# Latent attention: eight pairs of heads in straight line, and a pair's last outputs moved into the next pair

## The diff under test

The loop becomes straight code for eight pairs, and every address and semaphore count is a constant. Nothing is made for a ninth pair: in the last pair the eight rotations, the 18 steps of scores with their maxima, and the two turned maxima fall away, and so do the zero weights for it. A pair's last outputs, which stood behind its step 35, are made in step 0 of the next pair, and the sum that follows is made in step 2. GpSimd copies a pair's values after the second rotation and not after the first.

```diff
-        SUM = {7: 0, 13: 1, 25: 2}
+        SUM = {2: (-1, 3), 7: (0, 0), 13: (0, 1), 25: (0, 2)}
...
+        def unit_after(pair, t):
+            if t == 0:
+                return (pair - 1, len(units) - 1) if pair >= 1 else None
+            return next(((pair, u) for u, (g, js) in enumerate(units) if js[-1] == t - 1), None)
+
+        def rope_after(pair, t):
+            return t // 4 if t % 4 == 0 and t < 4 * NR and pair + 1 < PAIRS else None
+
+        def turn_at(pair, t):
+            p, g = TURN.get(t, (PAIRS, 0))
+            return (pair + p, g) if pair + p < PAIRS else None
+
+        def sum_at(pair, t):
+            p, g = SUM.get(t, (-PAIRS, 0))
+            return (pair + p, g) if pair + p >= 0 else None
+
+        def scores_at(pair, t):
+            ahead, y = divmod(t + AHEAD, NI)
+            return (pair + ahead, y) if pair + ahead < PAIRS else None
...
-            with pe.Fori(0, PAIRS // 2) as two:
-                for b in range(2):
-                    pair = two * 2 + b
...
-                    for t in range(NI):
-                        keyed(pair, b, t)
-                        if rope_at(t) is not None:
-                            bank_free(t)
-                            rope(pair + 1, rope_at(t))
-                        if t in TURN:
-                            bank_free(t, 1)
-                            maxima_turned(pair + TURN[t][0], TURN[t][1])
-                        if t in SUM:
-                            bank_free(t, 1)
-                            summed(pair, SUM[t])
-                        if unit_after(t) is not None:
-                            outputs(pair, b, unit_after(t))
-                        ahead, y = divmod(t + AHEAD, NI)
-                        scores(pair + ahead, b ^ ahead, y, two + (b + ahead) // 2)
-                    outputs(pair, b, len(units) - 1)
-                    bank_free(NI)
-                    summed(pair, G - 1)
...
+            for pair in range(PAIRS):
+                for t in range(NI):
+                    keyed(pair, t)
+                    if rope_after(pair, t) is not None:
+                        bank_free(pair, t)
+                        rope(pair + 1, rope_after(pair, t))
+                    if turn_at(pair, t) is not None:
+                        bank_free(pair, t, 1)
+                        maxima_turned(*turn_at(pair, t))
+                    if sum_at(pair, t) is not None:
+                        bank_free(pair, t, 1)
+                        summed(*sum_at(pair, t))
+                    if unit_after(pair, t) is not None:
+                        outputs(*unit_after(pair, t))
+                    if scores_at(pair, t) is not None:
+                        scores(*scores_at(pair, t))
+            outputs(PAIRS - 1, len(units) - 1)
+            bank_free(PAIRS - 1, NI)
+            summed(PAIRS - 1, G - 1)
```

More of the change, by code:

```diff
@@ L919, in latent_attention @@
         wl_o = sb("wl_o", [P, P])
-        wr = {"q": sb("wr_q", [QR, PAIRS + 2, P]), "k": sb("wr_k", [P, PAIRS + 2, P])}
+        wr = {"q": sb("wr_q", [QR, PAIRS, P]), "k": sb("wr_k", [P, PAIRS, P])}
         ws = {n: sb("ws_" + n, [t.shape[0], P]) for n, t in wr.items()}
@@ L937, in latent_attention @@
         rb = sb("rb", [P, 2, GT])
-        vall = sb("vall", [P, TILES, HEADS + 2, VW])
+        vall = sb("vall", [P, TILES, HEADS, VW])
         vp = sb("vp", [P, 2, 2, TILES, 32])
@@ L963, in latent_attention @@
         WS, VS = len(wr), 2
-        WZ = 8
+        WZ = 6
         block = st.enter_context(nc.Block())
@@ L988, in latent_attention, with score_bank @@
                  for js in [(2 * u, 2 * u + 1) for u in range(2 * g)] + [(4 * g,), (4 * g + 1, 4 * g + 2)]]
-        def unit_after(t):
-            return next((u for u, (g, js) in enumerate(units) if js[-1] == t - 1), None)
+        def unit_after(pair, t):
[13 more added lines that the diff above has]
+            return (pair + ahead, y) if pair + ahead < PAIRS else None
+        def score_bank(pair, y):
+            return (4, 0, 2)[y % 3] if pair == 0 and y < AHEAD else 4
         def last_unit(u):
             return u + 1 == len(units) or units[u + 1][0] != units[u][0]
-        def rope_at(t):
-            return t // 4 if t % 4 == 0 and t < 4 * NR else None
         @block.sync
@@ L1013, in _ @@
                 for h in range(2):
-                    sp.dma_start(wr[n][:, 0:PAIRS, 64 * h:64 * h + RD], src[:, :, h, :]).then_inc(z["wl_in"], 16)
+                    sp.dma_start(wr[n][:, :, 64 * h:64 * h + RD], src[:, :, h, :]).then_inc(z["wl_in"], 16)
                     for lo in (0, hf):
                         at = 64 * h + RD + lo
-                        sp.dma_start(wr[n][:, 0:PAIRS, at:at + hf], src[:, :, h, hf - lo:RD - lo]).then_inc(z["wl_in"], 16)
+                        sp.dma_start(wr[n][:, :, at:at + hf], src[:, :, h, hf - lo:RD - lo]).then_inc(z["wl_in"], 16)
             sp.wait_ge(z["qd_copied"], G)
             sp.wait_ge(z["kd_copied"], G)
-            for pair in range(PAIRS + 1):
+            for pair in range(PAIRS):
                 if pair >= 2:
@@ L1025, in _ @@
                     for h in range(2):
-                        sp.dma_start(dst[64 * h + RD + 1:64 * h + QS, pair % 2, :], src[(2 * pair + h) % HEADS * CD:((2 * pair + h) % HEADS + 1) * CD, :]).then_inc(z[f"qk_rows_{pair % 2}"], 16)
+                        sp.dma_start(dst[64 * h + RD + 1:64 * h + QS, pair % 2, :], src[(2 * pair + h) * CD:(2 * pair + h + 1) * CD, :]).then_inc(z[f"qk_rows_{pair % 2}"], 16)
         @block.gpsimd
         def _(pool):
-            fills = [(t[:, PAIRS:PAIRS + 2, :], 0.0) for t in wr.values()] + [(mean_kv[:, :], 1.0 / KR)]
-            fills += [(kT[:, :, :], 1.0), (qT[:, :, :], 0.0), (vall[:, :, :, :], 1.0), (vp[:, :, :, :, :], 0.0), (rpm[:, :, :, :, :], -3.0e38)]
+            fills = [(mean_kv[:, :], 1.0 / KR), (kT[:, :, :], 1.0), (qT[:, :, :], 0.0), (vall[:, :, :, :], 1.0), (vp[:, :, :, :, :], 0.0), (rpm[:, :, :, :, :], -3.0e38)]
             def fill(n):
@@ L1035, in fill @@
                 pool.wait_ge(z["wl_zero"], n + 1)
-            for n in range(3):
-                fill(n)
+            fill(0)
             for n in range(1, G + 2):
@@ L1046, in _ @@
                     nc.gpsimd.tensor_tensor(lrs[:, :], lms[:, :], neg_half[:, 0:GT // P], ALU.pow).then_inc(z["lat_pow"], 1)
-                fill(n + 2)
+                fill(n)
             pool.wait_ge(z["wl_in"], WL)
@@ L1053, in pair_weights @@
                 for m, n in enumerate(wr):
-                    copy_on_pool(nc, ws[n][:, :], wr[n][:, bass.ds(pair, 1), :].rearrange("p a c -> p (a c)"),
+                    copy_on_pool(nc, ws[n][:, :], wr[n][:, pair, :],
                                  zeros[0:wr[n].shape[0], :]).then_inc(z["ws_ready"], 1)
@@ L1059, in pair_values @@
                 for h in range(2):
-                    nc.gpsimd.tensor_tensor(vp[:, b, h, :, 0:VW], vall[:, :, bass.ds(pair * 2 + h, 1), :].rearrange("p t a d -> p t (a d)"),
+                    nc.gpsimd.tensor_tensor(vp[:, b, h, :, 0:VW], vall[:, :, pair * 2 + h, :],
                                             zeros[:, 0:VW].unsqueeze(1).to_broadcast([P, TILES, VW]), ALU.add).then_inc(z["vp_ready"], 1)
@@ L1078, in _ @@
             pair_weights(1)
-            with pool.Fori(0, PAIRS // 2) as two:
-                for b in range(2):
[L1081 to L1086, removed]
+            for pair in range(1, PAIRS):
+                for j in range(NR):
+                    turned(pair, pair % 2, j)
+                    if j == 1:
+                        pair_values(pair, pair % 2)
+                if pair + 1 < PAIRS:
+                    pool.wait_ge(z["a_ready"], (pair + 1) * NR)
+                    pair_weights(pair + 1)
         @block.tensor
@@ L1093, in latents @@
                     pe.wait_ge(z["wl_in"], WL)
-                    pe.wait_ge(z["wl_zero"], 3)
+                    pe.wait_ge(z["wl_zero"], 1)
                 else:
@@ L1155, in heads_rows, with scores @@
                 return slice(64 * h, 64 * h + QS)
-            def early_bank(y):
-                return (4, 0, 2)[y % 3]
-            def scores(pair, b, y, twos):
+            def scores(pair, y):
                 g, kind = s_items[y][0:2]
-                early = isinstance(pair, int)
-                bank = early_bank(y) if early else 4
+                b, bank, early = pair % 2, score_bank(pair, y), pair == 0 and y < AHEAD
                 if y == first[g]:
@@ L1167, in scores @@
                 if y == 0:
-                    pe.wait_ge(z[f"qk_rows_{b}"], 64 * (twos + 1))
-                    if not isinstance(pair, int):
+                    pe.wait_ge(z[f"qk_rows_{b}"], 64 * (pair // 2 + 1))
+                    if pair >= 1:
                         pe.wait_ge(z["rows_cleared"], 2 * pair)
@@ L1200, in maxima_turned, with keyed @@
                 mm.then_inc(z["m_ready"], 1)
-            def keyed(pair, b, t):
+            def keyed(pair, t):
```

(49 more changed lines are left out.)

## The program it belongs to

```python
kv_c = x @ W_kv
kv_c = kv_c * rsqrt(mean(kv_c * kv_c, -1) + EPS) * g_kv
q_c = x @ W_q
k_content = heads(kv_c @ W_kdec, 8);  v = heads(kv_c @ W_vdec, 8)
q_content = heads(q_c @ W_qdec, 8)
k_rope = rope(heads(x @ W_krope, 32)); q_rope = rope(heads(q_c @ W_qrope, 32))
q = concat([q_content, q_rope], -1);  k = concat([k_content, k_rope], -1)
scores = einsum('bhqd,bhkd->bhqk', q, k) / sqrt(40)
scores = where(causal, scores, -inf)
out = einsum('bhqk,bhkd->bhqd', softmax(scores), v)
return out @ W_o
```

## Baseline

| what | value |
|---|---|
| time, median of 3 runs | 5265.4 us (5253.43 to 5268.99) |
| the profiled execution: its time, its span | 5250.07 us, 5247.9 us |
| TensorE matmul busy over the span | 4961.6 us (95%) |
| VectorE busy | 3839.2 us (73%) |
| ScalarE busy | 3594.2 us (68%) |
| GpSimd busy | 3597.6 us (69%) |
| mean granted TensorE clock, full speed as 1 | 0.951 |

### Its profile

One profiled execution on the slowest core, in us unless ns is written; L12 is line 12 of the kernel. 1 busy time (PEld: TensorE's weight loads), 2 busy tenths in 40 slices (PEclk: granted clock), 3 DMA queues, 4 the chain that ended last, 5 costly groups with the idle time before them and its releaser, 6 DMA issues. The chain is left out here.

```text
span 5247.9 us, 143424 instructions
## 1 busy us (share of the span) xinstructions
PE 4961.6 (95%) x46348; PEld 3103.1 (59%) x46348; DVE 3839.2 (73%) x8399; ACT 3594.2 (68%) x10738; POOL 3597.6 (69%) x4498
## 2 busy tenths in 40 slices
PE   7999999999999997899999997999999999999998
PEld 4666666666666663344444443666666666666665
DVE  5888878888788882455555555888878888788885
ACT  4888888888888882133333332888878878788785
POOL 6988888888888882211111123988888888888884
PEclk8999999999999996598988898999999999999998
DMA  2122122221212211000000001122121221212211
GB/s 74 47 58 52 45 60 50 56 54 47 58 49 60 50 47 20 5 3 3 3 3 3 3 3 48 48 51 59 45 60 48 53 56 44 60 48 56 53 45 34
DMA packets 296849, 217.73 MB, mean 41 GB/s; under 512 B 82028, under 2 KB 293608, under 8 KB 295144
## 3 DMA queue, kind: packets, MB, share of 16 engines
q1 hardware_dynamic: 296072, 208.01, 15.8%
HBM read 40.83 MB, written 1.05 MB: 8 GB/s over the span
## 5 line engine op out<-in xcount | busy, mean ns | idle before, releaser
L541 POOL TENSOR_TENSOR inv<-ssm,neg_half 128x8 f32<-128x8 f32 x768 | 1364.3, 1776 | 119.8 <-DVE ssm L860 55.3
L555 POOL TENSOR_TENSOR rot<-t 128x256 f32<-128x256 f32 x1536 | 1124.6, 752 | 335.8 <-DVE t L849 267.2
L732 ACT ACTIVATE prob<-ps,nmx,inv 128x96 f32<-128x96 f32 x3072 | 1288.1, 434 | 55.7 <-DVE nmx L846 44.0
L628 PE MATMUL ps<-w_qkv,xs 128*128 128x512 f32 x1536 | 874.3, 652 | 59.1 <-issue 28.8
L1361 ACT ACTIVATE ptl<-ps_l 128x1024 f32<-128x1024 f32 (+1 forms) x288 | 281.2, 977 | 707.9 <-PE ps_l L1222 560.3
L835 DVE TENSOR_REDUCE mx<-ps 128x4 f32<-128x384 f32 x768 | 424.5, 553 | 385.6 <-PE ps L655 382.9
L732 ACT ACTIVATION_READ_ACCUMULATOR prob<-ps,nmx,inv 128x1 f32 x3072 | 632.1, 206 | 0.0
L725 ACT COPY vt<-ps 128x256 f32<-128x256 f32 x768 | 286.4, 373 | 470.3 <-PE ps L666 458.7
L819 DVE TENSOR_TENSOR t<-ps,tab_s 128x256 f32<-128x256 f32 x1536 | 573.1, 412 | 36.2 <-issue 28.4
L827 DVE TENSOR_TENSOR prob<-prob,rec 128x384 f32<-128x384 f32 x768 | 562.6, 732 | 26.4
L716 ACT ACTIVATE sq<-ps 128x512 f32<-128x512 f32 x768 | 472.9, 616 | 109.1 <-PE ps L628 107.4
(11 more groups left out here) (192 smaller groups left out, 8291.2 us busy)
## 6 DMA issues: line engine op xcount, KB each, us to landing
vs<-vt SPq DMA_DIRECT2D x768, 96.0 KB, 2.2
vs<-vt SPq DMA_DIRECT2D x768, 64.0 KB, 2.0
vs<-vt SPq DMA_DIRECT2D x768, 32.0 KB, 1.8
xs<-x_a SPq DMA_DIRECT2D x384, 32.0 KB, 1.9
w_qkv<-in_L_ffn_Wqkv SPq DMA_DIRECT2D x48, 256.0 KB, 3.8
w_qkv<-in_L_ffn_Wqkv SPq DMA_DIRECT2D x48, 128.0 KB, 3.1
w_o<-in_L_ffn_Wo SPq DMA_DIRECT2D x12, 512.0 KB, 4.1
w<-in_L_ffn_W SPq DMA_DIRECT2D x12, 341.0 KB
```

What stands on the lines that cost most here:

```text
L541: nc.gpsimd.tensor_tensor(inv[:, n % 4], ssm[:, n % 2], neg_half[:, 0:2 * HU], ALU.pow).then_inc(z["inv_ready"], 1)
L555: nc.gpsimd.tensor_tensor(rot[:, n % 4, half[w]], t1[:, n % 2, half[w]], t2[:, n % 2, half[w]], ALU.add).then_inc(z["rotated_" + w], 1)
L628: pe.matmul(ps[:, j % 2, :], xs[:, j // UT % 2, :], w_qkv[:, 0:2, u * 256:(u + 1) * 256], start=True, stop=True).then_inc(z["qk_ready"], 1)
L732: e = nc.scalar.activation(prob[:, n % 2, h, :], scores[:, h % 2, h // 2, :], ACT.Exp, scale=inv[:, n % 4, h:h + 1], bias=nmx[:, n % 2, h: ...
```

## Forecast, written ahead of the run

TensorE was taken to set the walk's pace, busy 27 to 29 of every 30 us. Pair ends 12.7, clock 36 and ninth pair 32 us sum to 81 us off, so about 5185 us, range 5150 to 5225 us.

## Timing with the edit

The kernel now needs 1.5% less time.

The changed kernel takes 5178.9 us (median of 4 runs, 5162.74 to 5193.97) against 5263.81 us (4 runs, 5253.43 to 5268.99): ratio 0.9848, 95% interval 0.9819 to 0.9877. That is 85 us less by the medians, 80 us by the ratio. The profiled execution took 5162.74 us, with a span of 5160.7 us.

The account below looks back on a forecast made before the run.

Parts of the forecast that it names:

- The clock: Behind the three loop returns: 15.3 us of clock lost each, against 3.3 us at other ends; 36 us come off.
- The ninth pair: Work dropped from the last pair: 21.6 us of score steps, 8.4 us of rotations, about 2.5 us of turned maxima; 32 us.
- ScalarE's exponential: Last pair's steps without next-pair scores: the exponential, 0.98 us, stays below TensorE's remaining work of about 1.46 us a step.
- The pair ends: Seven inner ends: copy waits of 0.68 us and three return stands of 2.63 us vanish, covered by other matmuls; 12.7 us.
- The way to slower: All seven ends lose 15.3 us of clock, last pair's second half runs at half clock; about 5290 us; slower 0.02.

## Looking back

### Why the prediction was right

It said 5185 us and 5178.9 us was measured; its sum of 81 us stands against 85. **The main cause is the loop's return.** At each of the three returns TensorE stood 2.6 to 3 us with nothing to issue, and behind each the clock went from 2.4 to 1.2 GHz for about 30 us. Writing the loop out, and nothing else (the straight kernel), took 5234.24 us against 5267.3: a ratio of 0.9923 (0.9898 to 0.9949), which is 41 us, or 33 us by the medians. Stands of 2.1 us put into that straight kernel at the same three places brought the time of before back: 5273.7 us, 1.0002 (0.9988 to 1.0016). The second cause, nearly as large, is the ninth pair, 30 us by the traces and by the ratios, 37 us by the medians. Point by point:

- *The clock: a return costs 12 us more of clock than an end without one, and the three returns come down to such ends, 36 us.* Right in mechanism; that the size came out so near was partly luck. The 12 us set 60 us around a return against 30 us around an end without one. Over the same stretch, from a pair's last sum to the next pair's third, the kernel before shows less (length, five engines' busy time, granted clock, DMA; without and with a return):

```profile
2315.61:2404.52 88.91, 84.33 (x542) 38.16 (x543) 48.57 (x64) 30.33 (x31) 16.06 (x14) 0.88 0.01 2
2438.45:2534.00 95.55, 88.73 (x542) 40.11 (x542) 48.57 (x64) 31.55 (x32) 16.05 (x14) 0.84 0.01 2
```

  On the mean the three stretches with a return took 95.7 us and the four without 88.0: 7.8 us more, 2.8 of it standing, so 5 us of clock a return, and 15 us in all if the returns only came down to those ends. They came down further: putting three stands back into the straight kernel cost 41.6 us, 6.3 of it standing, which is 11.8 us of clock each. After the change the walk became 82.7 us shorter in the traces; without the ninth pair (29.8), the three stands (8.3) and seven pair ends at 1.7 us (12.0) some 32.6 us are left for the clock. But not all of it came from the returns: the prediction's sum gave the ends without a return nothing, and two of the three stretches without a return among the first six became 7.7 and 8.0 us shorter, only 1.7 of it by the moved outputs. The low spells also fall differently from one execution to the next: the straight kernel has one of 28 us behind pair 1's end, and the changed kernel with the outputs put back at the pair's end, which has the same steps there, has none. The Trainium skill's page "TensorE: Matmul & The Clock Gate" (Part 1) names two states of this clock's gate, 1.2 and 2.4 GHz; the windows of 5 us in the last section, with 0.50 and 1.00 and in-between values only where the level changes, agree.
- *The ninth pair: 18 steps at 1.2 us, eight rotations and two turned maxima, 32 us.* Right; 29.8 us by the traces: the last pair's stretch up to step 25 took 97.55 us, a full pair at the same clock 113.95 us, which is 16.4 us; and behind step 25 the walk took 20.5 us and not 33.9, 13.4 us. The runs give 30.5 us by the ratios, between straight kernels with and without a ninth pair (0.9923 and 0.9865), and 37 us by the medians.
- *ScalarE's exponential stays below TensorE's 1.46 us in the thinned steps.* This step was a little off. In the last pair's second half, after, TensorE waits for ScalarE every second step, which takes part of the expected gain back:

```profile
3096.86 1.99 PE L1236 MATMUL ps_l<-qT,kT 41*128 41x512 f32 x8
3099.11 1.06 PE L1251 MATMUL ps_l<-ptl,vp 128*32 128x512 f32 x8 [0.27 <-ACT ptl L1374]
3100.11 1.99 PE L1236 MATMUL ps_l<-qT,kT 41*128 41x512 f32 x8
```

  Two steps take 3.25 us (3096.86 to 3100.11), where I had counted twice 1.46.
- *The pair ends: seven waits of 0.68 us and three stands of 2.63 us, 12.7 us, and other matmuls cover the moved waits.* Too small, 20.3 us in the traces: 8.3 us of standing and 1.7 us a pair, a stretch at full clock of 115.66 us in the straight kernel with the outputs at the pair's end against 113.95 us with them moved. TensorE's waits in the walk, kernel before (for whom, us in total, times, longest),

```profile
PE ps_l L1210 <- issue: 8.3, 3, 3.0
PE ps_l L1265 <- ACT osb L1365: 5.5, 8, 0.7
```

  and after:

```profile
PE ps_l L1280 <- ACT osb L1378: 0.8, 1, 0.8
```

  The prediction counted the copy's wait alone. In the changed kernel with the outputs put back at the pair's end, two more waits stand in the next pair's first steps, both for VectorE's maxima:

```profile
2687.13 0.93 PE L1203 MATMUL ps_l<-kT,qT 41*128 41x128 f32 x8 [0.48 <-DVE rpm L1457]
...
2689.18 0.92 PE L1203 MATMUL ps_l<-kT,qT 41*128 41x384 f32 x4 [0.48 <-DVE rpm L1460]
...
2691.47 1.07 PE L1251 MATMUL ps_l<-ptl,vp 128*32 128x256 f32 x12 [0.52 <-ACT ptl L1374]
```

  With the outputs and the sum in those steps both are gone: 0.78 us of the copy's wait, at full clock, and twice 0.48 make the 1.7 us. The wait for an exponential in step 3 stays, 0.52 us here and 0.63 us in the changed kernel. ScalarE, in order, clears the next pair's two rows there (3.84 us for both, from 2676.43 in the changed kernel), and the exponential behind them is late.
- *The way to slower, every end losing the clock and a last pair at half clock,* did not come: the last pair's stretch has a clock of 1.00. Its price was also summed too low: four ends without a return at 12 us are 48 us, not some 35. The low clock that is left in the changed kernel lies mostly in spells of 14 to 17 us: at a pair's start (2446 to 2460), in mid-pair (2825 to 2839, 2944 to 2958) and in a pair's second half (2753 to 2771). The runs don't say what sets those spells off, and they differ between kernels that share these steps.

What the moved outputs alone are worth in time, 9 us by the ratios (0.9865 with them put back at the pair's end, 0.9848 with them moved; the intervals overlap) and 18 us by the medians (5196.89 and 5178.9 us), is not settled by the times; 12 us is a reading of single stretches in the traces. Nor do single traces settle the share of the returns: the straight kernel's traced walk is 13 us shorter than that of the kernel before (897.4 against 910.5 us), where the times say 33 to 41 us, since the three pairs with a return in them are 30.3 us shorter and the others 17.1 us longer.

### What to carry to other kernels

Where TensorE sets the pace, a stand of two or three microseconds may cost several times its length (here 2.1 us cost 14 us, and 2.3 us in another order of the work 8 to 12 us), since what comes behind it runs at half clock: look at the granted clock in the 30 us behind every loop return and stage end, and not at the idle time alone. Writing out a loop of few rounds is worth trying if the profile shows idle time called "issue" at the return and a lower clock after it. A pipeline that prepares the next item in a loop also prepares one too many, and its price can be read beforehand from the rows of a step.

### What the runs showed of the hardware

The half clock outlasted the stand by far, though TensorE had no idle time at all in it. Windows of 5 us, kernel before, around a return (length, TensorE busy, clock, DMA):

```profile
2435.00:2440.00 5.00, 3.20 (x24) 1.00 0.29 56
2440.00:2445.00 5.00, 2.85 (x19) 0.60 0.02 3
2445.00:2450.00 5.00, 5.00 (x24) 0.50 0.00 0
...
2465.00:2470.00 5.00, 5.00 (x12) 0.50 0.00 0
2470.00:2475.00 5.00, 4.55 (x32) 0.83 0.00 0
2475.00:2480.00 5.00, 4.98 (x40) 1.00 0.00 0
```

TensorE was busy 5.00 of 5 us from 2445 on, and the clock came back only behind 2470. In the changed kernel with stands of 2.3 us ahead of pairs 2, 4 and 6 it first came back 9 us behind the one at 2681. What decides how long it lasts was not tried.

The return itself costs more than a branch: the Trainium skill's page "Advanced Engine Details and Errata" (Control Flow Timing) gives about 51 ns for an unconditional one. The traces show 2.63 to 3.01 us of standing on TensorE at the three returns and none at the same place in straight code; the measurement decides here. What fills that time was not tried.

Executions of one kernel differ: the changed kernel's four lie 31 us apart (5162.74 to 5193.97), so a single profile says little about 10 us.
